# Setting up one batch at a time: the first batch ahead of the attention pairs, the others beside them

**Trace summary.** The page is one execution under the profiler, slowest core; times in us unless marked ns, Lnnn a source line. Parts: engine busy times, 40 slices in busy tenths (PEclk is TensorE's granted clock), DMA queues, the critical chain, the costliest instruction groups (busy, mean ns, idle before and its releaser), DMA issues.

```text
span 763.7 us, 13614 instructions
## 1 busy us (share of the span) xinstructions
PE 673.5 (88%) x4911; PEld 483.1 (63%) x4911; DVE 472.9 (62%) x941; ACT 340.1 (45%) x696; POOL 403.6 (53%) x387
## 2 busy tenths in 40 slices
PE   2659999999999999999999998899990657899996
PEld 1537676777666676767677665499990445565554
DVE  4746777777798767887677985433432364345444
ACT  1236666656575746666656663323320112222221
POOL 6438777776867779787879765540007750000000
PEclk9569999999999999999999999999995677799999
DMA  9530000000000000000000001557723100011110
GB/s 278 143 110 1 2 1 1 1 2 1 1 2 2 5 8 8 8 5 2 7 6 4 6 2 54 168 148 219 200 55 87 45 24 1 0 32 32 31 31 27
DMA packets 55767, 33.61 MB, mean 44 GB/s; under 512 B 13825, under 2 KB 54264, under 8 KB 55578
## 3 DMA queue, kind: packets, MB, share of 16 engines
q1 hardware_dynamic: 51722, 28.53, 13.3%
q0 software_dynamic: 2048, 3.28, 1.5%
q10 hardware_dynamic: 1936, 0.99, 0.5%
HBM read 25.83 MB, written 7.86 MB: 44 GB/s over the span
## 4 chain that ended last, share of the span: by engine, by line
PE 72%; DVE 11%; POOL 8%; issue 4%; DMA 2%; ACT 1%; SPq 1%; POOLq 0%; ACTq 0%; DVEq 0%
PE PS L737 10%; PE PS L724 10%; PE PS L659 6%; PE PS L672 6%; PE PS L1044 4%; PE PS L693 4%; PE PS L682 4%; PE PS L941 4%; PE PS L1031 4%; PE PS L1034 4%; POOL oT L589 3%; PE PS L718 3%; PE PS L951 3%; PE PS L746 2%; PE PS L782 2%
## 5 line engine op out<-in xcount | busy, mean ns | idle before, releaser
L1440 DVE TENSOR_REDUCE part_max<-PS 128x2 f32<-128x768 f32 x128 | 122.3, 956 | 54.4 <-PE PS L693 53.8
L489 POOL TENSOR_TENSOR p_sum<-p_sum,pT_all 128x512 f32<-128x512 f32 x94 | 119.7, 1274 | 41.6 <-ACT pT_all L1199 38.2
L475 POOL TENSOR_TENSOR rk<-ssm,neg_half 128x8 f32<-128x8 f32 x64 | 110.3, 1724 | 5.3
L1199 ACT ACTIVATE pT_all<-PS,mask_bias 128x512 f32<-128x512 f32 x128 | 85.2, 691 | 57.8 <-PE PS L724 57.8
L724 PE MATMUL PS<-qT,kT 64*128 64x256 f32 x768 | 99.5, 379 | 0.0
L737 PE MATMUL PS<-pT_all,v_cur 128*64 128x256 f32 x768 | 93.5, 383 | 0.0
L724 PEld LDWEIGHTS PS<-qT,kT 64*128 64x128 f32 x768 | 74.3, 190 | 9.5
L589 POOL DMA_INDIRECT oT<-slots_out,dest_out x32 | 33.1, 1033 | 76.5 <-DMA slots_out<-actT 67.4
L659 PE MATMUL PS<-w_qkv,actT 128*128 128x128 f32 x512 | 69.1, 280 | 1.8 <-DVE actT L1413 1.8
L1432 DVE TENSOR_TENSOR kn<-PS,rk 128x512 f32<-128x512 f32 x64 | 43.9, 686 | 34.4 <-POOL rk L475 34.3
L659 PEld LDWEIGHTS PS<-w_qkv,actT 128*128 128x128 f32 x512 | 63.8, 196 | 2.2 <-issue 2.2
(11 more groups left out here) (233 smaller groups left out, 1190.7 us busy)
## 6 DMA issues: line engine op xcount, KB each, us to landing
slots_in<-zero_row SPq DMA_DIRECT2D x1, 2560.0 KB, 10.8
w_qkv<-slots_in SPq DMA_DIRECT2D x32, 80.0 KB, 2.2
slots_out<-actT SPq DMA_DIRECT2D x32, 80.0 KB, 2.0
w_g<-in_L_ffn_wg SPq DMA_DIRECT2D x16, 128.0 KB, 2.4
w_u<-in_L_ffn_wu SPq DMA_DIRECT2D x16, 128.0 KB, 2.5
oT<-in_L_ffn_wg SPq DMA_DIRECT2D x16, 128.0 KB, 2.5
oT<-in_L_ffn_wu SPq DMA_DIRECT2D x16, 128.0 KB, 2.5
ctxT<-in_L_ffn_wd SPq DMA_DIRECT2D x16, 128.0 KB, 2.8
```

The costliest lines, as they stand in the source:

```text
L475: g.tensor_tensor(rk[:, part], ssm[:, part], neg_half[:, 0:8], ALU.pow).then_inc(rk_done, 1)
L489: g.tensor_tensor(p_sum[n % 2][:, :, :], first[:, :, :], pT[c][:, :, :], ALU.add) \
L1199: s_.activation(pT[c][:, :, :], src, ACT.Exp, bias=mask_bias[:, tile_c:tile_c + 1]) \
L1440: v_.tensor_reduce(part_max[:, i // 2, i % 2, :], PS[:, M_BANK:M_BANK + 2, 0:NKEY // 2], AX.X, ALU.max) \
```

**Timings so far.**

| what | before |
|---|---|
| median of 3 runs | 769.93 us (769.73 to 770.9) |
| profiled execution | 765.82 us, span 763.7 us |
| PE busy | 673.5 us (88%) |
| DVE busy | 472.9 us (62%) |
| POOL busy | 403.6 us (53%) |
| ACT busy | 340.1 us (45%) |
| POOL `rk` power of the norms (L475) | 64 at 1724 ns mean |
| POOL `p_sum` add (L489) | 94 at 1274 ns mean |
| DVE row maxima (L1440) | 128 at 956 ns mean |
| one steady pair (in the chain, the weighing of values, L737, starts at 75.63, 88.31 and 100.99 us) | 12.68 us |
| DVE `hide` of one batch (L1413) | 0.73 us |
| chain that ended last | PE 72%, DVE 11%, POOL 8%, issue 4% |

**Reference program.**

```
x: (4, 256, 128)   ctx_1024: (4, 512, 128)   mask: (4, 512), all true
latents = layernorm(x)
# first attention, 16 heads of 64, for each batch
xn = layernorm(ctx) * g + b
ln = layernorm(latents) * g + b
q = ln @ Wq;  k, v = [xn; ln] @ Wkv             # 512 + 256 = 768 keys
sim = rmsnorm(q) * scale @ rmsnorm(k).T
out = softmax(where(mask, sim, min)) @ v  -> @ Wout + bout
# then routed experts, the second attention (on raw ctx and a mask ff0), experts again
```

**Modification.** The setup is cut by batch. Ahead of the pairs only batch 0 is loaded first, normalized, transposed and hidden. For batches 1, 2 and 3 the same operations stand in pieces in iterations 0 to 6 of the pairs: `prepared(n, step)` names the batch whose piece of step 0, 1 or 2 stands in iteration n. Their transposes use the banks of the row maxima. The addition of `bout` to `x_tok` moves from iteration 0 to iteration 6. The four row maxima of pair 0 use two sets of banks in turn, and the sums and scalings of pair 1 stand among them. The transposes of `ff0` and of the centroids follow those of pair 0's keys. Loads of the other batches' rows follow the first projection's weights, and the centroids' loads follow the vector rows.

```diff
+        FILLS = (["raw0", "vec", "ctx0", "lat0", "cent", "ff00", "ff01"]
+                 + [f"{kind}{b}" for b in range(1, NB) for kind in ("raw", "ctx", "lat")])
...
+        def max_bank(m, i):
+
+            return V_BANK if m == 0 and i % 2 else M_BANK
+
+        def prepared(n, step):
+
+            b = (n + 2 - step) // 2
+            return b if (n - step) % 2 == 0 and 1 <= b < NB else None
...
-            sp.dma_start(ctx_tok[:, 0:8, :], A["ctx_1024"].rearrange("b (t p) d -> p (b t) d", p=P)[:, 0:8, :]) \
-                .then_inc(ld_ctx, 16)
-            sp.dma_start(ctx_tok[:, 8:16, :], A["ctx_1024"].rearrange("b (t p) d -> p (b t) d", p=P)[:, 8:16, :]) \
-                .then_inc(ld_ctx, 16)
+            ctx_in = A["ctx_1024"].rearrange("b (t p) d -> p (b t) d", p=P)
+            sp.dma_start(ctx_tok[:, 0:CTB, :], ctx_in[:, 0:CTB, :]).then_inc(ld_ctx0, 16)
...
+            sp.dma_start(ctx_tok[:, CTB:, :], ctx_in[:, CTB:, :]).then_inc(ld_ctx, 16)
...
+            def setup_pow(first, n):
+
+                tiles = slice(first, first + n)
+                link(g.tensor_scalar(ve[:, tiles], mv[:, tiles, 1], 1e-5, None, ALU.add))
+                g.tensor_tensor(rstd[:, tiles], ve[:, tiles], neg_half[:, 0:n], ALU.pow).then_inc(set_rstd, 1)
+
+            def x_pow(b):
+                pool.wait_ge(set_stats, 8 * b + QT)
+                setup_pow(CT + QT * b, QT)
+
+            def c_pow(b):
+                pool.wait_ge(set_stats, 8 * b + QT + CTB)
+                setup_pow(CTB * b, CTB)
+
+            def h_pow(b):
+                pool.wait_ge(set_stats, 8 * b + 8)
+                setup_pow(CT + QT * b, QT)
+
+            def find_hidden(b):
+                cols = slice(SC * b, SC * (b + 1))
+                g.tensor_scalar(hidden[:, cols], hidden[:, cols], 0.0, None, ALU.is_equal).then_inc(hidden_ready, 1)
+
+            x_pow(0)
+            c_pow(0)
+            h_pow(0)
             pool.wait_ge(ld_hidden, 16)
-            g.tensor_scalar(hidden[:, :], hidden[:, :], 0.0, None, ALU.is_equal).then_inc(hidden_ready, 1)
-
-            pool.wait_ge(stats0, XT)
-            link(g.tensor_scalar(ve[:, CT:], mv[:, CT:, 1], 1e-5, None, ALU.add))
-            g.tensor_tensor(rstd[:, CT:], ve[:, CT:], neg_half[:, 0:XT], ALU.pow).then_inc(rstd0, 1)
-            pool.wait_ge(stats0, CT + XT)
-            link(g.tensor_scalar(ve[:, 0:CT], mv[:, 0:CT, 1], 1e-5, None, ALU.add))
-            g.tensor_tensor(rstd[:, 0:CT], ve[:, 0:CT], neg_half[:, 0:CT], ALU.pow).then_inc(rstd0, 1)
-
-            pool.wait_ge(stats0, CT + 2 * XT)
-            link(g.tensor_scalar(ve[:, CT:], mv[:, CT:, 1], 1e-5, None, ALU.add))
-            g.tensor_tensor(rstd[:, CT:], ve[:, CT:], neg_half[:, 0:XT], ALU.pow).then_inc(rstd0, 1)
+            find_hidden(0)
...
                     norm(n + 1, 1)
+                b = prepared(n, 0)
+                if b:
+                    x_pow(b)
+                b = prepared(n, 1)
+                if b:
+                    h_pow(b)
...
                     add(n, 1)
+                b = prepared(n, 0)
+                if b:
+                    c_pow(b)
+                b = prepared(n, 1)
+                if b:
+                    find_hidden(b)
...
-                if n == 0:
+                if n == HP - 2:
+
                     pool.wait_ge(ld_bc, 64)
                     g.tensor_tensor(x_tok[:, :, :], x_tok[:, :, :], bout_b[:, :].unsqueeze(1)
                                     .broadcast_to([P, XT, D]), ALU.add).then_inc(xb_ready, 1)
...
+            def turn_raw(k):
+                if k == 0:
+                    pe.wait_ge(ld_ctx0, 16)
+                else:
+                    pe.wait_ge(ld_ctx, 16)
+                for i in range(CTB):
+                    last = t.transpose(PS[:, 3 if k == 0 else X_BANK, i * P:(i + 1) * P], ctx_tok[:, CTB * k + i, :],
+                                       ident[:, :])
+                last.then_inc(set_filled, 1)
...
+            def turn_ctx(b):
+                pe.wait_ge(set_normed, 6 * b + CTB)
+                for i in range(CTB):
+                    last = t.transpose(PS[:, 0 if b == 0 else X_BANK, i * P:(i + 1) * P], ctx_n[:, CTB * b + i, :],
+                                       ident[:, :])
+                last.then_inc(set_filled, 1)
...
+            turn_raw(0)
+            turn_vec()
+            turn_ctx(0)
+            turn_lat(0)
...
-                if m > 0 or i > 0:
+                if m > 0:
                     pe.wait_ge(m_read, 4 * m + i)
+                elif i > 1:
+                    pe.wait_ge(m_read, i - 1)
                 for h in range(2):
                     rows = slice(h * DH, (h + 1) * DH)
-                    last = t.matmul(PS[:, M_BANK + h, 0:NKEY // 2], qTb[rows, qt * P:(qt + 1) * P],
+                    last = t.matmul(PS[:, max_bank(m, i) + h, 0:NKEY // 2], qTb[rows, qt * P:(qt + 1) * P],
                                     kTb[rows, half * (NKEY // 2):(half + 1) * (NKEY // 2)], start=True, stop=True)
...
             project_v(0, "V0")
             project_kq(1, 0)
+            turn(0, 0)
             project_kq(1, 1)
-            for f in range(N_EARLY, len(SETUP)):
-                setup_fill(f, SETUP[f][0])
-            turn(0, 0)
             turn(0, 1)
-            pe.wait_ge(s0_dve, sum(1 for s in SETUP if s[1] == "dve"))
-            pe.wait_ge(s0_act, sum(1 for s in SETUP if s[1] == "act"))
+            turn_cent()
+            for k in range(QT):
+                turn_ff0(k)
+            pe.wait_ge(set_dve, kept("cent"))
             for i in range(4):
+                if i == 1:
+                    pe.wait_ge(set_act, kept("ff01"))
                 maxima(0, i)
             shift_rows(0)
             scores(0, 0)
             turn(1, 0)
...
+                b = prepared(n, 1)
+                if b:
+                    pe.wait_ge(set_act, kept(f"raw{b}"))
+                b = prepared(n, 2)
+                if b:
+                    pe.wait_ge(set_act, kept(f"ctx{b}"))
+                    pe.wait_ge(set_dve, kept(f"lat{b}"))
                 if after:
...
                     turn(n + 2, 0)
+                b = prepared(n, 0)
+                if b:
+                    pe.wait_ge(m_read, 4 * (n + 1) + 4)
+                    turn_raw(b)
+                b = prepared(n, 1)
+                if b:
+                    pe.wait_ge(m_read, 4 * (n + 1) + 4)
+                    turn_ctx(b)
+                    turn_lat(b)
...
                 exps(n, 1)
+                b = prepared(n, 2)
+                if b:
+                    keep_ctx(b)
+                b = prepared(n, 1)
+                if b:
+                    keep_raw(b)
...
+            def take_x(b):
+                dve.wait_ge(ld_x if b else ld_x0, 16)
+                setup_stats(CT + QT * b, [x_tok[:, i, :] for i in range(QT * b, QT * (b + 1))])
+
+            def take_ctx(b, lo=0, hi=CTB):
+                dve.wait_ge(ld_ctx if b else ld_ctx0, 16)
+                setup_stats(CTB * b + lo, [ctx_tok[:, CTB * b + i, :] for i in range(lo, hi)])
...
+            take_x(0)
...
+            take_ctx(0)
+            normalize_x(0)
+            take_h(0)
+            normalize_ctx(0)
+            normalize_h(0)
...
             sum_squares(1, 0)
+            dve.wait_ge(set_filled, filled("cent"))
+            v_.tensor_copy(centT[:, :], PS[:, 3, 0:NG + NE]).then_inc(set_dve, 1)
+            sum_squares(1, 1)
             row_maxima(0, 0)
+            scale_kq(1, 0)
             row_maxima(0, 1)
             row_maxima(0, 2)
+            scale_kq(1, 1)
 
...
+                b = prepared(n, 1)
+                if b:
+                    take_h(b)
                 row_maxima(n, 3)
                 negate_maxima(n)
-                if after:
+                if after and n:
                     sum_squares(n + 1, 1)
+                b = prepared(n, 0)
+                if b:
+                    take_x(b)
                 if ts == 4:
                     compare_groups(tb)
                 elif ts == 5:
...
                     add(n - 1, 5)
                 if ts == 2:
                     layernorm(0, tb)
-                if after:
+                b = prepared(n, 0)
+                if b:
+                    take_ctx(b, 0, CTB // 2)
+                b = prepared(n, 1)
+                if b:
+                    normalize_ctx(b, 0, CTB // 2)
+                if after and n:
                     scale_kq(n + 1, 0)
+                b = prepared(n, 1)
+                if b:
+                    normalize_ctx(b, CTB // 2, CTB)
...
                     scale_kq(n + 1, 1)
+                b = prepared(n, 0)
+                if b:
+                    take_ctx(b, CTB // 2, CTB)
+                b = prepared(n, 2)
+                if b:
+                    keep_lat(b)
...
                     divide(n - 1)
+                b = prepared(n, 2)
+                if b:
+                    hide(b)
...
                     row_maxima(n + 1, 1)
```

(220 more changed lines are left out.)

6 lines of the change are left out of this document (removed).

**Effect.** The edit saved 1.6% of the run time.

| what | before | after |
|---|---|---|
| median of 4 runs | 769.83 us (768.48 to 770.9) | 757.31 us (755.44 to 758.55) |
| ratio, 95% interval | 1 | 0.9837 [0.9821, 0.9853] |
| profiled execution, span | 765.82 us, 763.7 us | 755.44 us, 753.7 us |

The kernel is 12.5 us faster (757.31 against the predicted 758).

The account below looks back on a forecast made before the run. The prediction took a serial setup to bound the kernel before the pairs and PE, busy 51.66 of 52 us, in them. Its terms, -19 + 5 + 2, gave about -12 us: 758 us, between 753 and 764.

Parts of the forecast that it names:

- The start: Setup ahead of the pairs: with a quarter of the rows, vector rows at about 12 us, projection near 15.5, 16 us earlier.
- From the projection to the first scores: Stretch of 20.4 us before: two sets of banks, pair 1's scalings between maxima and three hides fewer save about 3 us.
- The transposes: In the pairs: 30 transposes go to a full PE, at 0.66 us for four, giving back about 5 us.
- The late keys: In the pairs: scaled keys already come 0.26 us late for PE, so 2 us of late keys are added.
- POOL's powers: In the pairs: pieces put 3.2 to 3.8 us on POOL, as two powers, or a power and a comparison.
- The addition of `bout`: In the pairs: the addition fits where the change puts it; no cost was given.
- The other side: Even iterations: pieces overfill POOL and DVE, delaying exponentials 3 us in each of seven iterations, about 772 us; slower given 0.04.

**Why the prediction was right.**

The main cause of the 12.5 us is the shorter serial setup. Work on one batch's rows in place of four lets the first projection start at 15.83 us in place of 31.36 and the first scores at 32.33 in place of 51.72. With the pieces for batches 1, 2 and 3 left out altogether, so that only this earlier start and the reordering are left, the kernel took 747.78 us, 21 us less than the 769.1 us of the kernel before on the same chip. The pieces then give back 9.5 us, to 757.31.

- **The start.** The prediction had the first projection near 15.5 us, with the vector rows landing at about 12; it started at 15.83 and they landed by 12.13. It took these loads for the new limit, which holds, but their order is not the main cause of the gain: with the loads in their old order the projection still started at 18.73 us, and the kernel took 760.12 us. So 12.6 of the 15.5 us come from the smaller amount of work.
- **From the projection to the first scores.** About 3 us were to be saved here by two sets of PSUM banks for pair 0's row maxima, by scalings of pair 1 put between the maxima, and by three `hide` fewer; it was 3.9 (20.36 down to 16.50). The banks account for 0.8 us: with one set the stretch took 17.32 us. In the chain of the kernel before, the three `hide` stand in this stretch with 1.87 us, and in that of after there are none. No run put them back alone, and the rest was not separated either:

```profile
39.66 1.87 DVE actT L1413 x3
```

- **The transposes.** For 30 transposes put into PE's full stream, 5 us were reckoned, at 0.66 us for four. With the transposes alone left of the pieces, the seven distances from pair 0's weighing of values to pair 7's grew by 3.1 us in all. The mis-sized term is the price of four: 0.66 us is the length of a timeline row of four transposes of keys, and such rows overlap their neighbours (with the transposes alone left, the row of the setup at 48.27 us begins before the one of 0.66 us from 47.78 has ended). In the chain of after, four transposes of the setup advance PE by only 0.44 us:

```profile
48.78 0.44 PE PS L647 x4
...
62.76 0.44 PE PS L660 x4
```

- **The late keys.** 2 us were added for scaled keys that come late for PE, since one such wait of 0.26 us stood in the trace before. This term was too small and in the wrong place. The pieces on DVE and POOL cost 4.6 us in the same distances, and PE waited 4.5 us for row maxima against 0.6 for keys. The 0.26 us was no sign of a steady lateness: it came once, behind POOL's addition of `bout` in iteration 0, and with the addition in iteration 6 and no pieces a wait of 0.21 us for keys stands there instead. Idle shares do not bound the waits: DVE was idle 16 of 96.8 us, and PE waited for it. What counts in the two orders tried is whether a piece stands ahead of what PE needs next; with the normalizations of x and h moved from between two maxima to places ahead of the scalings, the waits went from the maxima to the keys and the seven distances kept their sum (96.95 us against 96.82).
- **POOL's powers.** The estimate took about 1.7 us for each power that the pieces add. On 2 values a partition they took 0.72 us and on 4 values 1.04 us. POOL was not the limit: the chain that ended last has PE, DVE and issue between the weighings of pairs 0 and 7, and no work of POOL.
- **The addition of `bout`.** The prediction said that it fits where it goes, in iteration 6. It does not. Beside its 2.36 us on POOL the last `hide` took 2.03 us on DVE, and PE waited 1.23 us for a maximum. With the addition one iteration later `hide` took 0.68 us and that distance 13.37 us in place of 14.67.
- **The other side.** Had the pieces cost 3 us in each of seven iterations, the gain would have been gone. They lengthened six distances by 0.9 to 2.0 us each over those without pieces.

In sum the prediction had 19 us earlier and 7 given back; the traces show 19.4 and 9.4 (the first pair, which is 0.9 longer, and 0.7 behind the pairs among them). The mechanism is the one forecast: an earlier start, and part of it lost again in the pairs. That the amount given back came near is in part luck, since the transposes were priced 1.9 us too high and the waits for DVE 2.6 us too low. So is the median within 1 us of the forecast: by the traces the gain is 10.0 us and not 12.

The medians lie 2.5 us further apart than the traces, and no run shows where those lie. The pairs are an unlikely place: from pair 8 on, each distance agrees within 0.02 us in all the traces. From the start of the last pair's weighing to the end of the span it was 298.2 us in the trace of before and 298.9 in that of after, but 300.9 with the addition of `bout` one iteration later and 301.4 with the loads in their old order, though these two have the code of after in that part.

**What to carry to other kernels.**

Work that all batches share ahead of a pipeline is worth cutting to what the first step needs even when the pipeline is full: 12.5 us were left of 21. Of what was given back, 3.1 us were the full engine's own new work, and more, 4.6 us, was its waiting for a helper that was itself idle a sixth of the time. Idle time of a helper engine is no room for work by itself; look in its order for what the full engine waits for next. And look at what the other engine does in the same moment: an addition on GpSimd made a copy on VectorE three times as long.

**What the runs showed of the hardware.**

- Two kinds of DVE instruction were held up while POOL added: `hide`, a predicated copy of 128x512, took 2.03 us beside the 2.36 us addition and ended 0.6 us behind it, against 0.67 to 0.73 us otherwise; two normalizations of 128x128 took 1.00 to 1.03 us, six times out of six, beside an addition of 1.26 to 1.27 us, and 0.59 to 0.62 us beside a power. With the same normalizations of h moved beside a power, they too took 0.59 us. The row maximum at 81.52 us, which reads PSUM, kept to 0.96 us beside the addition at 81.81. The Trainium skill, page "SBUF — State Buffer", section "Who interferes with whom", says that GpSimd and VectorE share a pair of ports that one instruction holds to its end, and names VectorE instructions with two SBUF inputs, and single-input ones in a two-port mode, as those that contend. The additions agree with it. The power, which ran for 1.99 us from 74.47 and did not hold the normalizations at 74.80, does not agree with a hold for the whole instruction. In which mode the normalizations ran no run shows.
- POOL's power depends on its size: 0.72, 1.04, 1.74 and 2.94 us for 2, 4, 8 and 16 values a partition.
- Between the first projection and the first scores PE's granted clock was 0.67 before and 0.95 after, and a pass of maxima of pair 0 took 0.47 to 0.51 us before and 0.34 after. The engine runs at 1.2 or 2.4 GHz, and the two numbers are means over the stretch. In the kernel before, PE was busy 3.06 us of the 12 from 40 to 52 us, with 0.57 granted; what the clock alone is worth of the 3.9 us saved there was not separated.
